# Attention loop of a two-layer transformer: a new order of work on every engine

**Profile.** How to read it: one execution, slowest core, us unless ns; L and a number is a source line. 1 busy time by engine, 2 the same in 40 slices (tenths; PEclk the granted TensorE clock), 3 DMA queues, 4 the chain that set the end, 5 groups by cost and what they waited for, 6 DMA issues and landing times.

```text
span 487.5 us, 6505 instructions
## 1 busy us (share of the span) xinstructions
PE 410.9 (84%) x2128; PEld 309.4 (63%) x2128; DVE 269.7 (55%) x567; ACT 203.7 (42%) x373; POOL 213.7 (44%) x327
## 2 busy tenths in 40 slices
PE   4867997798887758999999999989996999398275
PEld 3646786676675534888888888657764788133132
DVE  1367778977975243543011100258768687459885
ACT  0434655755744421522222221354422345697561
POOL 4228656767646222121111111146775675264153
PEclk9987999999997885999999999989998999699697
DMA  8499800000000002555664520230000000000013
GB/s 270 139 338 388 295 2 14 9 24 23 1 22 25 21 19 77 163 190 186 226 226 153 187 94 31 83 121 1 1 1 1 0 0 1 0 2 1 0 65 108
DMA packets 20105, 42.72 MB, mean 88 GB/s; under 512 B 2359, under 2 KB 14482, under 8 KB 17900
## 3 DMA queue, kind: packets, MB, share of 16 engines
q1 hardware_dynamic: 18188, 37.06, 22.8%
q0 software_dynamic: 1888, 5.30, 3.1%
HBM read 31.56 MB, written 11.14 MB: 88 GB/s over the span
## 4 chain that ended last, share of the span: by engine, by line
PE 52%; DVE 19%; issue 12%; POOL 10%; ACT 5%; DMA 1%; POOLq 0%; DVEq 0%; SPq 0%; ACTq 0%
PE ps L686 40%; PE ps L762 3%; PE ps L725 3%; POOL wbuf L621 3%; POOL rstd L511 2%; PE ps L788 2%; DVE pool L1419 2%; DVE den L1428 2%; DVE mx L1413 2%; DVE mx L1414 1%; DVE wbuf L1644 1%; DVE wbuf L1783 1%; DVE pool L1422 1%; DVE hmaxs L1739 1%; DMA w0b<-in_w 1%
## 5 line engine op out<-in xcount | busy, mean ns | idle before, releaser
L686 PE MATMUL ps<-dspT,wbuf 128*128 128x256 f32 x256 | 57.9, 385 | 0.0
L686 PE MATMUL ps<-wbuf,pool 128*128 128x256 f32 x256 | 56.4, 379 | 0.0
L1263 ACT ACTIVATE pool<-ps,b 128x256 f32<-128x256 f32 x64 | 26.7, 470 | 70.5 <-PE ps L686 70.5
L1173 ACT ACTIVATE xn<-x,nmr,rstd 128x256 f32<-128x256 f32 (+1 forms) x64 | 35.0, 594 | 45.7 <-POOL nmr L513 44.1
L686 PEld LDWEIGHTS ps<-dspT,wbuf 128*128 128x128 f32 x256 | 49.0, 194 | 6.9 <-issue 0.3
L686 PEld LDWEIGHTS ps<-wbuf,pool 128*128 128x128 f32 x256 | 48.6, 190 | 6.6
L1587 DVE TENSOR_TENSOR pool<-ps,b 128x512 f32<-128x512 f32 x8 | 5.5, 692 | 84.8 <-PE ps L686 84.8
L596 POOL DMA_INDIRECT expert_rows_by_token<-pool,eids x16 | 15.7, 980 | 83.1 <-DVE pool L1587 80.7
L534 POOL TENSOR_TENSOR pool<-pool,rden 128x1232 f32<-128x1232 f32 x16 | 36.0, 2251 | 11.4 <-DVE rden L1432 11.3
L506 POOL TENSOR_TENSOR nmean<-zeroc,mv 128x2 f32<-128x2 f32 x32 | 7.0, 220 | 76.9 <-DVE mv L1400 76.9
L1155 ACT COPY pool<-ps 104x512 f32<-104x512 f32 x48 | 26.5, 585 | 23.4 <-PE ps L788 23.4
(11 more groups left out here) (217 smaller groups left out, 842.4 us busy)
## 6 DMA issues: line engine op xcount, KB each, us to landing
wbuf<-in_w SPq DMA_DIRECT2D x16, 1024.0 KB, 5.0
dispatched<-pool SPq DMA_DIRECT2D x4, 514.0 KB, 9.8
dsp<-dispatched SPq DMA_DIRECT2D x8, 257.0 KB, 5.7
expert_rows_by_token<-pool SPq DMA_DIRECT2D x4, 512.0 KB, 13.6
pool<-expert_rows_by_token SPq DMA_DIRECT2D x8, 256.0 KB, 4.5
out<-x SPq DMA_DIRECT2D x8, 256.0 KB, 2.1
x<-in_x SPq DMA_DIRECT2D x1, 1536.0 KB, 8.7
w0b<-in_w SPq DMA_DIRECT2D x4, 256.0 KB, 6.6
```

Of the source, the lines that this page charges most:

```text
L686: return pe.matmul(o, l, r, start=(k == 0), stop=(k == n - 1))
L1173: act.activation(dst(t), x[:, r.n * 2 + t, :], ACT.Identity, bias=nr[:, t:t + 1], scale=rr[:, t:t + 1]).then_inc(ap.sem, 1)
L1263: act.activation(hid[:, r.parity, f], ps[:, 2 + f // 2, (f % 2) * CAP:(f % 2 + 1) * CAP], ACT.Gelu_apprx_tanh, bias=b1[:, bass.ds(r.n * FK ...
```

**Starting point.**

| what | us |
|---|---|
| median of 3 runs (range) | 488.89 (488.36 to 489.2) |
| the profiled execution, its span | 489.45, 487.5 |
| busy in the span: PE, DVE, ACT, POOL | 410.9, 269.7, 203.7, 213.7 |
| first block's probabilities reach PE | 38.04 |
| `kv_freq`, the first work behind the loop on PE, starts | 184.38 |

**Computes.**

```python
x = x + tanh(g_xattn[0]) * L0_xattn(layernorm(x), ctx, Wq, Wk, Wv, Wo)   # softmax attention
x = x + tanh(g_ffn[0])   * L0_ffn(layernorm(x), wg, w1, b1, w2, b2)      # top-1 experts
x = x + tanh(g_xattn[1]) * L1_xattn(layernorm(x), ctx, ...)              # by FFT correlation
x = x + tanh(g_ffn[1])   * L1_ffn(layernorm(x), ...)                     # quantised, gated

def L0_ffn(x, wg, ...):
    gates = softmax(x @ wg); idx = argmax(gates); mask1 = one_hot(idx, E)
    locations1 = cumsum(mask1, axis=0) - 1.0
    mask1 = mask1 * (locations1 < C)          # C = 256: later tokens are dropped
    ...                                       # dispatch to slot idx*C + location, experts, combine
```

**Patch.** Router, gates, positions and scatter of a block run one round later or elsewhere in the round; the loop has B + 3 rounds. The statistics of the first normalisation are taken in three sets of blocks ahead of the loop, into buffers for all tiles. On DVE the row maximum and the reciprocal of the sum are split off and placed separately. The slots are computed by two-operand instructions, with positions counted from 0 (a strictly triangular matrix), the expert index already multiplied by CAP, and `keep` computed once behind the loop.

```diff
+SETS = ((0, 2), (2, 5), (5, B))
@@ gpsimd: scales of the first normalisation, by set
+            def scales1(i):
+                lo, hi = (2 * b for b in SETS[i])
+                at, shape = slice(lo, hi), [P, hi - lo]
+                gp.wait_ge(ln1, 2 * hi)
+                gp.tensor_tensor(nmean1[:, at], ...); gp.tensor_tensor(vare1[:, at], ...)
+                gp.tensor_tensor(rstd1[:, at], vare1[:, at], mhalf_n.broadcast_to(shape), ALU.pow).then_inc(rs1, 1)
+                gp.tensor_tensor(nmr1[:, at], nmean1[:, at], rstd1[:, at], ALU.mult).then_inc(rs1, 1)
...
@@ gpsimd body
                 if r.shift(2).valid:
                     keys(r.shift(2))
+                if r.shift(1).valid:
+                    values(r.shift(1))
+                if r.shift(-3).valid:
+                    scatter(r.shift(-3))
+                if r.n == 0:
+                    scales1(2)
+                if r.shift(1).valid:
+                    normalise(r.shift(1), 0)
                 if r.shift(-1).valid:
                     scales_of(r.shift(-1), ln2, rs2, ap2, mv2, vare2, rstd2, nmean2, nmr2)
                 if r.shift(1).valid:
-                    values(r.shift(1))
-                    normalise(r.shift(1), 0)
-                if r.shift(-2).valid:
-                    scatter(r.shift(-2))
-                if r.shift(3).valid:
-                    scales1(r.shift(3))
-                if r.shift(1).valid:
                     normalise(r.shift(1), 1)
-            for n in range(B + 2):
+            for n in range(B + 3):
@@ tensor body (b, n, n2, p, pp, p3 = r and its shifts by 1, 2, -1, -2, -3)
                 if n.valid:
                     scores(n, 0)
+                if p3.valid:
+                    positions(p3)
                 if b.valid:
                     turn(b, 0, 0)
                     turn(b, 0, 1)
...
                 if n2.valid:
                     turn_in(n2)
+                if pp.valid:
+                    turn_router(pp)
                 if n.valid:
                     scores(n, 1)
                 if b.valid:
                     turn(b, 1, 0)
                     turn(b, 1, 1)
-                if r.shift(-2).valid:
-                    positions(r.shift(-2))
                 if r.n == B:
...
+                if pp.valid:
+                    router(pp)
+                if b.valid:
+                    turn(b, 1, 2)
                 if n2.valid:
                     proj(n2)
                 if b.valid:
-                    turn(b, 1, 2)
-                if p.valid:
-                    turn_router(p)
-                if b.valid:
                     attend(b)
-                if p.valid:
-                    router(p)
@@ scalar body
-                if p.valid:
-                    copy_attended(p)
                 if b.valid:
                     copy_probs(b, 0, 0)
                     copy_probs(b, 0, 1)
...
                 if n.valid:
                     probs(n, 0)
-                if r.shift(-2).valid:
-                    gate(r.shift(-2))
+                if pp.valid:
+                    copy_router(pp)
                 if b.valid:
                     copy_probs(b, 1, 0)
                     copy_probs(b, 1, 1)
+                if n3.valid:
+                    norm1(n3)
+                if b.valid:
+                    copy_probs(b, 1, 2)
+                if n2.valid:
+                    copy_proj(n2)
+                if n.valid:
+                    probs(n, 1)
+                if pp.valid:
+                    gate(pp)
+                if b.valid:
+                    copy_attended(b)
                 if p.valid:
                     norm2(p)
...
@@ vector: slots
-                step(dv.scalar_tensor_tensor(slot[:, at], eidx[:, r.parity], float(CAP), pos[:], ALU.mult, ALU.add))
-                step(dv.tensor_scalar(keep[:, at], pos[:], float(CAP), None, ALU.is_le))
-                step(dv.tensor_scalar(skip[:], keep[:, at], -2.0 * SLOTS, 2.0 * SLOTS - 1, ALU.mult, ALU.add))
+                dv.tensor_tensor(slot[:], eidx[:, r.parity], pos[:, at], ALU.add).then_inc(sl.sem, 1)
+                dv.tensor_tensor(over[:], pos[:, at], capc[:], ALU.is_ge).then_inc(sl.sem, 1)
+                dv.tensor_tensor(over[:], over[:], farc[:], ALU.mult).then_inc(sl.sem, 1)
...
@@ vector body
+                if b.valid:
+                    inverse(b, 1)
+                if n.valid:
+                    largest(n, 0)
+                if p3.valid:
+                    place(p3, True)
                 if n.valid:
                     less_max(n, 0)
-                if pp.valid:
-                    choose(pp)
+                if p3.valid:
+                    place(p3, False)
                 if p.valid:
                     residual1(p)
                     norm2(p)
                 if n.valid:
                     sums(n, 0)
+                    largest(n, 1)
+                    inverse(n, 0)
                     less_max(n, 1)
                 if pp.valid:
-                    place(pp, True)
-                    place(pp, False)
-                if r.shift(3).valid:
-                    norm1(r.shift(3))
+                    choose(pp)
                 if n.valid:
                     sums(n, 1)
@@ vector, ahead of the loop
+            norm1(1)
             dv.wait_ge(consts.sem, CONSTS)
...
+            first = Round(0, 0, B)
+            largest(first, 0)
+            less_max(first, 0)
+            largest(first, 1)
+            less_max(first, 1)
+            sums(first, 0)
+            norm1(2)
+            inverse(first, 0)
+            sums(first, 1)
```

More of the change, by code:

```diff
@@ L200, in build @@
         rstd = sb("rstd", [P, 2])
+        st1 = sb("st1", [P, NT, 6])
+        mv1 = sb("mv1", [P, NT, 2])
+        vare1 = sb("vare1", [P, NT])
+        nmean1 = sb("nmean1", [P, NT])
+        nmr1 = sb("nmr1", [P, NT])
+        rstd1 = sb("rstd1", [P, NT])
         st2 = sb("st2", [P, 2, 6])
@@ L227, in build @@
         lm = sb("lm", [P, 2, E])
-        pos = sb("pos", [P, 2])
-        slot = sb("slot", [P, NT])
+        pos = sb("pos", [P, NT])
+        slot = sb("slot", [P, 2])
+        over = sb("over", [P, 2])
+        capc = sb("capc", [P, 2])
+        farc = sb("farc", [P, 2])
         keep = sb("keep", [P, NT])
-        skip = sb("skip", [P, 2])
         grec = sb("grec", [P, NT])
@@ L296, in build @@
         tan = stage("gates_tanh", 1)
-        ln1, rs1, ap1 = stage("ln1_statistics", 4), stage("ln1_rstd", 4), stage("ln1", 2)
+        ln1, rs1, ap1 = sem("ln1_statistics"), sem("ln1_rstd"), stage("ln1", 2)
         kb, vb = stage("keys_block_diagonal", 1), stage("values_block_diagonal", 1)
@@ L475, in _ @@
             const(gp.memset(zeroc[:], 0.0))
+            const(gp.memset(capc[:], float(CAP)))
+            const(gp.memset(farc[:], 2.0 * SLOTS))
             const(gp.memset(magicc[:], MAGIC))
@@ L482, in _ @@
             const(gp.memset(seen[:], 0.0))
-            const(gp.iota(iota8[:], [[1, E]], base=0, channel_multiplier=0, allow_small_or_imprecise_dtypes=True))
+            const(gp.iota(iota8[:], [[CAP, E]], base=0, channel_multiplier=0, allow_small_or_imprecise_dtypes=True))
             const(gp.iota(iotaT[:], [[1, TQ]], base=0, channel_multiplier=0, allow_small_or_imprecise_dtypes=True))
@@ L489, in _ @@
             const(gp.affine_select(out=ident[:], in_=ident[:], compare_op=ALU.not_equal, fill=1.0, base=0, pattern=[[-1, P]], channel_multiplier=1))
-            const(gp.affine_select(out=trib[:], in_=onesb[:], compare_op=ALU.is_ge, fill=0.0, base=0, pattern=[[1, P]], channel_multiplier=-1))
+            const(gp.affine_select(out=trib[:], in_=onesb[:], compare_op=ALU.is_ge, fill=0.0, base=-1, pattern=[[1, P]], channel_multiplier=-1))
             for m, n in ((headmask, DH), (keyrows, KB)):
@@ L548, in scatter @@
                                           oob_is_err=False).then_inc(scat[r.parity][t], 16)
[L550 to L554, removed]
+            mhalf_n, epsc_n, zeroc_n = (m[:, 0:1] for m in (mhalf, epsc, zeroc))
+            def scales1(i):
+                lo, hi = (2 * b for b in SETS[i])
+                at, shape = slice(lo, hi), [P, hi - lo]
+                gp.wait_ge(ln1, 2 * hi)
+                gp.tensor_tensor(nmean1[:, at], zeroc_n.broadcast_to(shape), mv1[:, at, 0], ALU.subtract).then_inc(rs1, 1)
+                gp.tensor_tensor(vare1[:, at], mv1[:, at, 1], epsc_n.broadcast_to(shape), ALU.add).then_inc(rs1, 1)
+                gp.wait_ge(rs1, 4 * i + 2)
+                gp.tensor_tensor(rstd1[:, at], vare1[:, at], mhalf_n.broadcast_to(shape), ALU.pow).then_inc(rs1, 1)
+                gp.wait_ge(rs1, 4 * i + 3)
+                gp.tensor_tensor(nmr1[:, at], nmean1[:, at], rstd1[:, at], ALU.mult).then_inc(rs1, 1)
+            scales1(0)
             gp.wait_ge(vpad, 16)
@@ L558, in _ @@
             keys(Round(0, 0, B))
-            scales1(Round(0, 2, B))
+            scales1(1)
             keys(Round(0, 1, B))
@@ L843, in body @@
             def body(r):
```

(76 more changed lines are left out.)

**Effect.** The kernel now needs 3.3% less time.

The changed kernel takes 472.61 us (472.32 to 473.54), against 488.85 us: a ratio of 0.9672, 95% interval 0.9655 to 0.9689. The profiled execution took 472.32 us, its span is 470.6 us. The whole difference lies in the attention loop: `kv_freq` starts at 167.68 us instead of 184.38 us, 16.7 us earlier, and behind it nothing of weight moves.

The account below looks back on a forecast made before the run. The prediction took a ring between PE and DVE to bound the attention loop's 17.3 us rounds. Its terms, -9 (five rounds) - 1 (the round after) + 3 (start) + 2 (drain) = -5 us, gave 484 us, range 479 to 489.

Parts of the forecast that it names:

- the ring: Attention loop: DVE's slots, router's transposes on PE (0.94 us wait), attend, router, scores, DVE's 1.76 us wait close the 17.3 us round.
- PE at its 15 us of work plus a few tenths of waits: a round of 15.5 us: Attention loop after the change: PE's work and short waits set a 15.5 us round, against 17.3 us before.
- DVE's round, put at about 14 us: Attention loop after the change: DVE, without the first normalisation, takes about 14 us a round with gaps.
- 5 x 1.8 = 9 us are saved: Attention loop, five fully loaded rounds of index 2 to 6: 1.8 us saved in each, 9 us together.
- The two costs: Start 3 us later, last six tiles' statistics between first sum and reciprocal; drain 2 us more, from a third round.
- Round 7: Round without further scores: wins 1 us, as the scatter no longer stands before POOL's second rescaling of the probabilities.
- The statistics' 1.1 us a round: DVE in the attention loop: loses the first normalisation, about 1.1 us with its gaps.

**Why the prediction was right in direction and wrong in size.**

The forecast was 484 us, 479 to 489; the kernel took 472.6 us. The main cause of the gain is that PE no longer waits in a round. Before, it paused 2.4 us in each (9.7 us in the four rounds of index 2 to 5), for two engines; after, a full round is PE's bare 14.15 us of matmuls, or DVE's 14.76 us once that is longer. More than half of that, 5.1 us, was for ACT's copies, which the forecast did not count; the other 4.6 us were for the slots, which it did.

*"What closes the round is a ring between the two"*, DVE and PE. Such a ring was there, but cutting it is worth little by itself. The forecast saw one path: slots at the end of DVE's round, the router's transposes, attend, scores, maxima. There were three causes. The slots had a second way into the next round, by POOL's scatter, the first normalisation's scales behind it, and ACT's copies behind those: with only the router moved off the first path the kernel took 496.5 us, with only the statistics moved off the second 489.6 us, and with both 487.1 us, two microseconds below before. The third was the hand-off between PE and ACT, 0.7 to 0.8 us each where a product follows directly on the turn whose copy it needs. Filling these gaps with other work of PE, DVE and POOL left as they were, brought 487.1 to 478.15 us; putting a single one back into the changed kernel cost 5.65 us. The waits of 0.7 us for ACT's copies stood in the trace of the kernel before, and the forecast did not price them. That the direction came out is owed to them too: with the ring and the second path cut the gain is 0.3%, and the rest came from an order of PE and ACT that the forecast did not count.

*"PE at its 15 us of work plus a few tenths of waits: a round of 15.5 us."* This is the step that failed, in both of its terms. The waits: with both paths from the slots cut, PE still paused 1.75 us a round, ahead of products that need an ACT copy, and the round took 16.45 us; in the change, which takes these out as well, PE paused 0.1 us a round. The work: PE's busy time of 14.98 us was taken as a floor, but it shrinks as the pauses go: the same 111 matmul records count 14.15 us when they stand back to back. The Trainium skill's page "Perfetto Trace Analysis", section "Identifying the Most-Contended Engine", says that matmul busy time is no good measure of how close TensorE is to its peak, because pipelined matmuls look smaller in the trace. This trace agrees: the same records look 0.8 us a round smaller once no pause comes between them. DVE's round, put at about 14 us, was 14.76 us; it held only round 5 (14.60 us) and round 6 back.

*"5 x 1.8 = 9 us are saved"*, in five rounds. The rounds of index 2 to 6 gave 17.3 us, 3.1 us each in the middle four and 4.9 us in the last. Rounds 0 and 1, which the forecast left out, gave 3.1 us more. The hand-offs stood there too (0.82 us each), and in round 1 some 1.4 us is router work that moved to a later round (PE has 94 records there against 107).

*The clock was not in the forecast.* In round 6 before, PE waited 4.44 us for the slots and then ran attend in 5.00 us, and the next one, in round 7, in 4.50 us, at mean granted clocks of 0.55 and 0.62; after, both take 2.81 us at 1.00. That is 2.19 + 1.69 = 3.9 us of the gain. That the clock stayed up because the pauses were shorter is not shown: it fell behind some short pauses and not behind others of the same length (last section).

*The two costs* were sized about right: the start +3 forecast, +2.4 measured, by the statistics (2.5 us) that now stand between the sum and its reciprocal; the drain +2 forecast, +3.0 measured, 1.4 us of it idle time of PE and the rest longer busy time (66 matmul records against 57, at a granted clock of 0.74 against 0.82).

*Round 7*, -1 forecast, -1.7 measured, came near by luck. The reason given was a scatter on POOL that no longer stands in the way; PE's idle time in that round did not fall, it went from 2.54 to 2.88 us. The gain is the faster clock of its attend, 1.69 us.

*First normalisation and slot instructions.* The statistics' 1.1 us a round was right as a length and wrong as a gain: alone it bought nothing, and put back into the new order it costs 2.8 us by the medians (475.45 us, 473.61 to 478.08). The two-operand slot instructions buy nothing: with the old ones the kernel took 473.03 us.

What stays open: from the kernel before with all three causes taken out, DVE and POOL in their old order (478.15 us), to the change there are 5.5 us, and 3.5 us between their profiled executions. In that kernel the rounds of index 2 to 5 took 61.07 us against 56.97 us in the change, 1.0 us a round: PE still waits 0.29 us for the router's copy and 0.24 us ahead of a turn, and its records count longer beside these pauses. Against that this kernel starts its loop 3.5 us earlier (36.91 against 40.42 us). Whether these two waits go by PE's and ACT's order alone, or only with DVE's and POOL's new order, was not tried.

**What to carry to other kernels.**

When a pipelined round is longer than its busiest engine's work, add up every recurring wait of that engine, by releaser, and take its gapless time, not its busy time, as the floor; a wait that is cut uncovers the next, so one path removed alone may bring nothing or cost time. Between a step and the product that needs another engine's copy of its result, put a piece of independent work as long as the copy. Look for every way by which a late result enters the next round, those through other engines' program order too.

**What the runs showed of the hardware.**

Tiny VectorE instructions were held until a GpSimd instruction ended. In the changed kernel the negation of 128x2 maxima takes 0.78 us; it ends at 108.84 us, as POOL's rescaling does, at 108.83 us (timeline):

```profile
106.58 2.25 POOL L545 TENSOR_TENSOR pool<-pool,rden 128x1232 f32<-128x1232 f32 x1 [1.03 <-DVE rden L1469]
```

```profile
108.06 0.78 DVE L1490 TENSOR_TENSOR ntop<-zeroc,top 128x2 f32<-128x2 f32 x1
```

In the changed kernel with the old slot instructions the one-operand form at that place is held alike, 0.79 us to 106.85 us, beside a POOL instruction that ends at 106.83 us:

```profile
104.58 2.25 POOL L545 TENSOR_TENSOR pool<-pool,rden 128x1232 f32<-128x1232 f32 x1 [1.03 <-DVE rden L1469]
```

```profile
106.06 0.79 DVE L1490 TENSOR_SCALAR ntop<-top 128x2 f32<-128x2 f32 x1
```

Unhindered, such instructions take 0.16 to 0.18 us. Four held ones a round (0.78, 0.58, 0.47 and 0.54 us) make up some 1.7 us of DVE's 14.76 us, an estimate from these rows. The Trainium skill's page "SBUF — State Buffer", section "Who interferes with whom", says that VectorE instructions with two SBUF inputs or in a 2-port mode and GpSimd instructions share a port pair that one holds for its whole instruction. These rows agree, but for the one-operand form no row shows the mode. One kind of row does not agree: 128x8 and 128x16 instructions of VectorE with two SBUF inputs ran unhindered (0.17 to 0.18 us) inside the 0.72 us span that the profile gives POOL's power function. Large DVE subtractions with one operand in PSUM ran at 1.08 to 1.12 us beside POOL's rescaling.

The granted clock fell after pauses of PE, but not after each, and the length of the last pause does not tell which. With the router moved alone, the projection of attended values ran in 3.15 and 2.90 us (granted clock 0.58 and 0.64) behind pauses of 2.75 and 2.38 us, and in its usual 1.89 us (1.00) behind one of 2.32 us. With the router moved and the first normalisation put ahead of the slots in the loop, attend ran in 4.34 us (0.63) behind a pause of 1.40 us; with the router moved and the statistics taken ahead of the loop, it ran in 2.81 us (1.00) behind one of 1.41 us.
